# ScalarE's own silu in place of tanh and a VectorE product, for conv outputs, the gates z and two of eight FFN gates

**Profiler page.** One profiled execution on the slowest core, in us unless ns is written; L12 is line 12 of the kernel. 1 busy time (PEld: TensorE's weight loads), 2 busy tenths in 40 slices (PEclk: granted clock), 3 DMA queues, 4 the chain that ended last, 5 costly groups with the idle time before them and its releaser, 6 DMA issues.

```text
span 967.4 us, 16378 instructions
## 1 busy us (share of the span) xinstructions
PE 881.5 (91%) x6377; PEld 620.9 (64%) x6377; DVE 678.2 (70%) x999; ACT 579.8 (60%) x1084; POOL 430.3 (44%) x366
## 2 busy tenths in 40 slices
PE   1989989999899989999899989999989998999896
PEld 1478756676566855677566765667556675667554
DVE  6267477784878667795877848786676958678555
ACT  1474477636675385745777376754857456763682
POOL 4050663453527263272635545372632726254352
PEclk9999999999999999999999999999999999999998
DMA  4430000002000020001000020000200010000100
GB/s 143 144 140 1 22 1 2 1 0 67 1 1 1 1 66 1 1 2 54 12 2 1 1 66 1 1 1 3 65 1 1 1 45 1 1 1 1 45 1 22
DMA packets 18811, 22.34 MB, mean 23 GB/s; under 512 B 2384, under 2 KB 17840, under 8 KB 18352
## 3 DMA queue, kind: packets, MB, share of 16 engines
q1 hardware_dynamic: 18736, 21.32, 6.7%
HBM read 13.95 MB, written 7.36 MB: 22 GB/s over the span
## 4 chain that ended last, share of the span: by engine, by line
PE 68%; DVE 17%; issue 7%; ACT 5%; POOL 1%; DMA 0%; SPq 0%; DVEq 0%; ACTq 0%; POOLq 0%
PE ps L509 25%; PE ps L517 15%; PE ps L560 6%; DVE acc L1049 5%; PE ps L537 5%; PE ps L541 4%; PE ps L703 4%; DVE lm L373 2%; PE ps L469 2%; ACT lm L866 2%; PE ps L568 2%; ACT lm L868 2%; PE ps L711 2%; DVE inter L1072 1%; DVE y L1037 1%
## 5 line engine op out<-in xcount | busy, mean ns | idle before, releaser
L373 DVE TENSOR_TENSOR lm<-lm,gm 128x512 f32<-128x512 f32 x200 | 176.4, 885 | 118.7 <-ACT lm L868 118.5
L866 ACT ACTIVATE lm<-ps 128x512 f32<-128x512 f32 x256 | 151.7, 593 | 156.0 <-PE ps L541 155.2
L868 ACT ACTIVATE lm<-lm 128x512 f32<-128x512 f32 x256 | 161.6, 631 | 8.0
L1049 DVE SCALAR_TENSOR_TENSOR acc<-pre,cw,acc 128x512 f32<-128x512 f32 x144 | 151.1, 1049 | 9.3 <-ACT halo L821 9.2
L373 POOL TENSOR_TENSOR lm<-lm,gm 128x512 f32<-128x512 f32 x56 | 75.0, 1339 | 166.5 <-ACT lm L868 166.5
L560 PE MATMUL ps<-lm,xpad 128*32 128x128 f32 x2048 | 110.0, 290 | 23.9 <-DVE y L1037 15.3
L517 PE MATMUL ps<-wdn,inter 128*128 128x256 f32 x512 | 125.3, 388 | 0.0
L780 ACT ACTIVATE th<-ps 128x512 f32<-128x512 f32 x96 | 57.3, 597 | 92.7 <-PE ps L509 92.3
L509 PE MATMUL ps<-xnt_h,wgu_h 128*128 128x512 f32 x256 | 107.3, 419 | 5.3 <-DVE gz L1090 3.3
L541 PEld LDWEIGHTS ps<-a,sel 96*128 96x128 bf16 x1024 | 79.5, 98 | 42.8 <-issue 11.9
L537 PE MATMUL ps<-sel,a3n 96*128 96x512 bf16 x256 | 99.7, 390 | 5.8 <-DVE xpad L1030 5.8
(11 more groups left out here) (172 smaller groups left out, 1535.0 us busy)
## 6 DMA issues: line engine op xcount, KB each, us to landing
xin<-in_hidden_states SPq DMA_DIRECT2D x16, 256.0 KB, 3.9
res<-in_hidden_states SPq DMA_DIRECT2D x16, 256.0 KB, 3.1
out<-res SPq DMA_DIRECT2D x16, 256.0 KB, 2.5
spline_w<-wv SPq DMA_DIRECT2D x3, 1032.0 KB, 4.9
raw_in<-in_in_proj_w SPq DMA_DIRECT2D x1, 1376.0 KB, 7.1
gz<-spline_w SPq DMA_DIRECT2D x1, 1024.0 KB, 5.3
raw_in<-spline_w SPq DMA_DIRECT2D x1, 1024.0 KB, 5.3
wv<-spline_w SPq DMA_DIRECT2D x1, 1024.0 KB, 4.9
```

The lines of the kernel that those rows point to most:

```text
L373: return eng.tensor_tensor(slot, slot, gm[:, k // G, :].unsqueeze(1).broadcast_to([P, 4, P]), ALU.mult)
L866: nc.scalar.activation(slot, pseg[k % 2][:], ACT.Relu, scale=-1.0).then_inc(sm["seg_read"], 1)
L868: nc.scalar.activation(slot, slot, ACT.Exp, scale=-1.0).then_inc(sm["l_ready"], 1)
L1049: ins = V.scalar_tensor_tensor(a, pre[:, j % 2, :, k:k + ST_B], cw[:, j, k:k + 1], a, ALU.mult, ALU.add)
```

**Old kernel.**

- time, median of 3 runs: 971.46 us
- the profiled execution: its time, its span: 969.13 us, 967.4 us
- TensorE busy: 881.5 us (91%)
- VectorE busy: 678.2 us (70%)
- ScalarE busy: 579.8 us (60%)
- GpSimd busy: 430.3 us (44%)
- chain that ended last: TensorE 68%, VectorE 17%, issue 7%, ScalarE 5%

**Task.**

```python
xn = layernorm(x)                                  # x: 2 x 2048 x 256
gate, hBC, dt = split(xn @ in_proj_w.T)            # 512, 768, 32
hBC = silu(depthwise_conv4(hBC) + conv_b)          # conv outputs: x (512), B (128), C (128)
dt = clip(softplus(dt + dt_bias), 0, 100)
y = chunked_scan(xs * dt, exp(segment_sum(A * dt)), B, C) + D * xs
y = y * silu(gate)                                 # gate: z in the kernel
y = rmsnorm(y) * norm_w @ out_proj_w.T
ffn = (silu(xn @ gate_w.T) * (xn @ up_w.T)) @ down_w.T   # 1024 wide, weights from splines
return x + y + ffn
```

**Patch.** Silu is made by one ScalarE instruction, straight to `u` (conv outputs), to `gz` (the gates z) or to `th` (FFN gates 6 and 7); FFN gates 0 to 5 keep tanh and the product. For gates 6 and 7 VectorE then has one product (with `up`) in place of two. The banks of z and of gates 6 and 7 are freed by ScalarE's instruction; the waits that guarded `gz` and `u` move to ScalarE. The tails of ScalarE and VectorE are put in a new order. The factors of 0.5 and 0.25 become 1 or 4, and one small scaling of `D` is dropped.

```diff
@@ -71,12 +70,11 @@
 PE_TAIL = [("YD", 30), ("GU", 6), ("YD", 31), ("DN", 5), ("Z", 0), ("GU", 7), ("CB", 0), ("BT", 0), ("OUT", 0),
            ("Z", 1), ("DN", 6), ("Z", 2), ("OUT", 1), ("OUT", 2), ("DN", 7), ("SS", 0), ("ET", 0), ("Z", 3),
            ("DD", 0), ("OUT", 3), ("XT", 0)]
-ACT_TAIL = [("GT", 6), ("CT", 4), ("CT", 5), ("ZT", 0), ("CT", 0), ("GT", 7), ("SQ", 0),
-            ("SQ", 1), ("CT", 1), ("BT", 0), ("ZT", 1), ("SQ", 2), ("ZT", 2),
+ACT_TAIL = [("GT", 6), ("CT", 4), ("CT", 5), ("SQ", 0), ("ZT", 0), ("GT", 7), ("CT", 0),
+            ("SQ", 1), ("BT", 0), ("ZT", 1), ("CT", 1), ("SQ", 2), ("ZT", 2),
             ("CT", 2), ("SQ", 3), ("ET", 0), ("SS", 0), ("ZT", 3), ("CT", 3), ("DD", 0)]
-DVE_TAIL = [("GM", 6), ("YS", 0), ("C", 4), ("Y", 0), ("C", 5), ("Z", 0), ("C", 0), ("Y", 1), ("GM", 7),
-            ("CB", 0), ("Y", 2), ("C", 1), ("Z", 1), ("Y", 3), ("Z", 2), ("C", 2),
-            ("Z", 3), ("C", 3), ("FIN", 0), ("XT", 0)]
+DVE_TAIL = [("GM", 6), ("YS", 0), ("Y", 0), ("Y", 1), ("GM", 7), ("CB", 0), ("Y", 2), ("Y", 3), ("FIN", 0),
+            ("XT", 0)]
 SSD_PART = ("YD", "YS", "Y", "SQ", "OUT", "SS", "FIN")
 START_PART = ("CB", "BT", "DD", "ET", "XT")
...
@@ -110,6 +108,19 @@
 PJ_BANKS = {True: 2, False: 4}
 assert NPJ == len(PJ[False])
 BY_ACT = ("DT", "X")
+SILU_J = 6
+
+
+def by_silu(kind, j):
+
+    return kind == "Z" or kind == "GATE" and j >= SILU_J
+
+
+def freed_by(kind, j):
+
+    return "pj_act" if kind in BY_ACT else "gate_tanh" if by_silu(kind, j) else "pj_dve"
+
+
 def m_by_dve(k):
...
@@ -125,18 +136,20 @@
     return pj_index(B, kind, j) % PJ_BANKS[B]
-def pj_freed(B, upto, by_act):
-
-    return sum((k in BY_ACT) == by_act for k, _ in PJ[B][:upto + 1])
-
-
-N_ACT, N_DVE = pj_freed(True, NPJ - 1, True), pj_freed(True, NPJ - 1, False)
+def pj_freed(B, upto, by):
+
+    return sum(freed_by(k, i) == by for k, i in PJ[B][:upto + 1])
+
+
+N_ACT, N_DVE = pj_freed(True, NPJ - 1, "pj_act"), pj_freed(True, NPJ - 1, "pj_dve")
 def pj_count(s, B, kind, j):
-    by_act = kind in BY_ACT
-    return (N_ACT if by_act else N_DVE) * s + pj_freed(B, pj_index(B, kind, j), by_act)
+    by = freed_by(kind, j)
+    if by == "gate_tanh":
+        return tanh_made(s, B, kind, j)
+    return (N_ACT if by == "pj_act" else N_DVE) * s + pj_freed(B, pj_index(B, kind, j), by)
 def pj_made(s, B, kind, j):
...
@@ -326,7 +339,8 @@
             if kind == "down":
                 w = slice(a0, a0 + 2)
-                return wdn[:, w, :], None, ps[:, :].rearrange("p (a h) -> p a h", a=2), 0.5
+                scale = 0.5 if a0 < SILU_J else 1.0
+                return wdn[:, w, :], None, ps[:, :].rearrange("p (a h) -> p a h", a=2), scale
             o = (kind == "up") * FFN
             c = slice(o + a0 * P, o + a0 * P + n)
             return wgu_h[:, b0, c], wgu_l[:, b0, c], ps[:, 0:n], 1.0
...
@@ -495,10 +509,12 @@
                 n = pj_index(B, kind, j)
                 if n >= PJ_BANKS[B]:
                     before = PJ[B][n - PJ_BANKS[B]]
-                    pe.wait_ge(sm["pj_act" if before[0] in BY_ACT else "pj_dve"], pj_count(s, B, *before))
+                    pe.wait_ge(sm[freed_by(*before)], pj_count(s, B, *before))
                 elif B:
-                    pe.wait_ge(sm["pj_dve"], N_DVE * s)
+                    nb = PJ_BANKS[s > 1]
+                    before = [item for i, item in enumerate(PJ[s > 1]) if i % nb == n][-1]
+                    pe.wait_ge(sm[freed_by(*before)], pj_count(s - 1, s > 1, *before))
             def project(s, B, kind, j, w_h, w_l, c0, m):
                 pj_free(s, B, kind, j)
...
@@ -760,25 +776,16 @@
                         w_h, w_l, ps, scale = weight_parts(kind, parts, psum[W_BANKS[n % len(W_BANKS)]])
                         nc.scalar.activation(w_h, ps, ACT.Copy, scale=scale).then_inc(sm["w_high"], 1)
-            def tanh_slot(s, B, kind, j):
-
-                i = TANH[B].index((kind, j))
-                before = TANH[B][i - 2] if i >= 2 else None
-                if before is None:
-                    if B:
-                        act.wait_ge(sm["u_ready"], CB * s)
-                        act.wait_ge(sm["pj_dve"], N_DVE * s)
-                elif before[0] == "C":
-                    act.wait_ge(sm["u_ready"], u_made(s, B, before[1]))
-                else:
-                    act.wait_ge(sm["pj_dve"], pj_count(s, B, *before))
-                return th[:, i % 2, :]
-
-            def pj_tanh(s, B, kind, j):
-                act.wait_ge(sm["pj_done"], pj_made(s, B, kind, j))
-                slot = tanh_slot(s, B, kind, j)
-                nc.scalar.activation(slot, pj[pj_bank(B, kind, j)][:], ACT.Tanh,
-                                     scale=0.5).then_inc(sm["gate_tanh"], 1)
+            def pj_tanh(s, B, j):
+
+                act.wait_ge(sm["pj_done"], pj_made(s, B, "GATE", j))
+                if j >= 2:
+                    act.wait_ge(sm["pj_dve"], pj_count(s, B, "GATE", j - 2))
+                elif B:
+                    act.wait_ge(sm["pj_dve"], N_DVE * s)
+                silu = j >= SILU_J
+                nc.scalar.activation(th[:, j % 2, :], pj[pj_bank(B, "GATE", j)][:], ACT.Silu if silu else ACT.Tanh,
+                                     scale=1.0 if silu else 0.5).then_inc(sm["gate_tanh"], 1)
             def step(s, A, B, kind, j):
                 r = s - 1
...
@@ -821,20 +828,26 @@
                     nc.scalar.activation(halo[:, j], batches[:, :, ST_B - CONV_K + 1:],
                                          ACT.Copy).then_inc(sm["pj_act"], 1)
                 elif kind in ("GU", "GT"):
-                    pj_tanh(s, B, "GATE", j)
+                    pj_tanh(s, B, j)
                 elif kind in ("Z", "ZT"):
-                    pj_tanh(s, B, "Z", j)
+                    act.wait_ge(sm["pj_done"], pj_made(s, B, "Z", j))
+                    if B:
+                        act.wait_ge(sm["y_gated"], XB * r + j + 1)
+                    nc.scalar.activation(gz[:, j, :], pj[pj_bank(B, "Z", j)][:], ACT.Silu).then_inc(sm["gate_tanh"], 1)
                 elif kind in ("C", "CT"):
                     act.wait_ge(sm["tap_done"], CB * s + j + 1)
-                    slot = tanh_slot(s, B, "C", j)
-                    nc.scalar.activation(slot, acc[:, j, :], ACT.Tanh, scale=0.5).then_inc(sm["silu_tanh"], 1)
+                    if B and j < XB:
+                        act.wait_ge(sm["y_gated"], XB * r + j + 1)
+                    elif B:
+                        act.wait_ge(sm["y_off"], NQ * s)
+                    nc.scalar.activation(u[:, j, :], acc[:, j, :], ACT.Silu).then_inc(sm["u_ready"], 1)
                 elif kind == "SQ":
                     act.wait_ge(sm["y_gated"], XB * r + j + 1)
                     if j < 2:
                         act.wait_ge(sm["s_psum"], NQ * r + NQ)
                     elif A:
                         act.wait_ge(sm["u_ready"], u_made(s, B, XB + j - 2))
-                    nc.scalar.activation(square(j), y[:, j, :], ACT.Square, scale=0.5).then_inc(sm["sq_ready"], 1)
+                    nc.scalar.activation(square(j), y[:, j, :], ACT.Square).then_inc(sm["sq_ready"], 1)
                 elif kind == "SS":
                     act.wait_ge(sm["ss_psum"], r + 1)
                     nc.scalar.activation(ss_sb[:], pseg[0][:, 0:NQ], ACT.Copy).then_inc(sm["ss_ready"], 1)
...
@@ -1069,37 +1077,26 @@
                     if j >= 2 or B:
                         dve.wait_ge(sm["f_used"], FB * s + j - 1)
-                    V.scalar_tensor_tensor(inter[:, j % 2, :], th[:, TANH[B].index(("GATE", j)) % 2, :], 1.0,
-                                           pj[pj_bank(B, "GATE", j)][:], ALU.add,
-                                           ALU.mult).then_inc(sm["pj_dve"], 1)
-                    dve.wait_ge(sm["pj_dve"], pj_count(s, B, "GATE", j))
+                    gated = th[:, j % 2, :]
+                    if j < SILU_J:
+                        gated = inter[:, j % 2, :]
+                        V.scalar_tensor_tensor(gated, th[:, j % 2, :], 1.0, pj[pj_bank(B, "GATE", j)][:], ALU.add,
+                                               ALU.mult).then_inc(sm["pj_dve"], 1)
+                        dve.wait_ge(sm["pj_dve"], pj_count(s, B, "GATE", j))
                     dve.wait_ge(sm["pj_done"], pj_made(s, B, "UP", j))
-                    V.tensor_tensor(inter[:, j % 2, :], inter[:, j % 2, :], pj[pj_bank(B, "UP", j)][:],
+                    V.tensor_tensor(inter[:, j % 2, :], gated, pj[pj_bank(B, "UP", j)][:],
                                     ALU.mult).then_inc(sm["pj_dve"], 1)
                 elif kind == "CB":
                     dve.wait_ge(sm["g_psum"], s + 1)
-                    V.scalar_tensor_tensor(gm[:], pseg[0][:].rearrange("p (q l) -> p q l", q=NQ), 0.25,
+                    V.scalar_tensor_tensor(gm[:], pseg[0][:].rearrange("p (q l) -> p q l", q=NQ), 1.0,
                                            causal[:].unsqueeze(1).broadcast_to([P, NQ, P]),
```

(32 more changed lines are left out.)

**Estimate beforehand.** The prediction took TensorE to bound the kernel where the change acts. Loads at the bodies' starts (10.3 us) plus body 0 (2.5), less 4.8 gained, made 8 us slower: 979 us, range 970.5 to 986 us.

**After the run.** The changed kernel took 992.92 us, the median of 20 executions (974.88 to 995.20); the kernel before took 971.00 us, the median of 20 (968.44 to 975.28). The kernel is slower either way. The times lie in groups, and the mean granted clock goes with them: three executions took 974.88 to 975.23 us at a clock of 0.978 to 0.980, four 981.93 to 988.82 us at 0.969 to 0.974, and the 13 had 0.962 to 0.972. The profiled execution took 992.87 us, with a span of 991.1 us.

A forecast was written before the change was run, and what follows sets the result against it.

The forecast's parts named there:

- a load on the chain: Between Relu and Exp at each body's start: a 1.28 us table load delays the first projection, eight times, 10.3 us.
- The time of 979 us: Whole kernel: predicted time, 8 us slower, with chance 0.78 for slower by over 0.2%.
- The loads before the first silu: In each of seven tails: one 1.28 us load, expected to fall into ScalarE's idle time before gate 6.
- Nine further loads in body 0: Body 0, alternating tanh, Exp and silu: about nine loads, 11.5 us of ScalarE's time, 2 to 3 us counted.
- A gain of 3 to 6 us from the lighter VectorE: Mainly the tails: removed products end the 3.3 us wait for gz and bring work forward perhaps 0.2 us per tail.
- The strongest other side: Silu shares Exp and tanh's table or its loads hide: about 966 us; faster by over 0.2% had chance 0.13.

**Why the prediction was right, and what it left out.**

The main cause of the measured outcome is one table load in each body and the fall of TensorE's clock that goes with it. Silu is not in the table that holds Exp, so after a tail full of silus the next body must load Exp's table again, and it does so between the first Relu and the first Exp, on the way to the body's first projection. The kernel before, with one tiny silu added in ScalarE's idle time at the end of each body, so that this load comes back between Relu and Exp, went from 970.56 to 995.26 us; the changed kernel, with Exp's table loaded in that idle time instead, came down from 993.65 to 974.08 us.

- **Slower, by a load on the chain: right.** The prediction said that Relu, Exp, `xnt_h`, `xnt_l` and the first projection all move by 1.28 us in each body. TensorE's pause before the first projection of bodies 2 to 7 went from 0.30 to 1.59 us, its waits for `xnt_l` from 3.0 to 12.0 us. The Trainium skill (ScalarE: Activation LUTs, "What ACT_TABLE_LOAD costs") gives 1283 ns for a load and 1380 ns more for a drain. Every load in these traces takes 1283 ns, as it says; a drain on top is not to be seen, as the pause grew by 1.29 us and not by 2.66.
- **The time of 979 us: near the 980 us that the ratio of 1.0093 gives, by luck.** The prediction added 10.3 us for eight loads and 2.5 us for body 0, took off 4.8 us for a lighter VectorE, and put the clock behind a longer pause of TensorE at nothing, without a reason. But the median of the changed kernel's executions was 993 us: 13 of 20 took 992.81 to 995.20 us, three 974.88 to 975.23, four something between, and 980 us is about the mean of the lower seven. In the profiled execution (992.87 us) the granted clock fell to 0.50 at the start of all six later bodies, where the first projection took some 2.5 us in place of 1.64, and in each body again behind the wait for `y`. With the load kept and the pause filled by seven matmuls of no use, the clock stayed at 1.00 at the bodies' starts in the traced execution, which took 974.88 us, 18 us less; the median of four was 979.16 us. So in those executions most of the 22 us is the clock and what follows from it, and the load's own delay is the smaller part.
- **The loads before the first silu hide in idle time: right.** In the tail of body 5 the load runs from 662.43 to 663.71 us, and ScalarE then still waits 1.27 us for gate 6.
- **Nine further loads in body 0, 2 to 3 us: the count was wrong.** There are five, three ahead of silu and two ahead of Exp. Silu's table holds tanh as well: in body 0 silu writes `u` at 63.07 us and tanh writes `th` at 63.60 us without a load between. The Trainium skill (ScalarE: Activation LUTs, "Table sets: the hidden batching unit") puts tanh in the set with exp and in others; the trace agrees for Exp and Tanh, between which the kernel before has no load. From its first to its 204th matmul the changed kernel lost 1.73 us (0.97 us earlier, then 0.76 us later), a little under the 2 to 3 us.
- **A gain of 3 to 6 us from the lighter VectorE: it came in the tails and did not last.** VectorE's busy time fell by 58 us and TensorE's wait for `gz`, 3.3 us, went away; laid beside the kernel before, TensorE's matmuls gained some 0.73 us in each of the seven tails, 5 us in all. But with no table switch at all (every silu replaced by tanh) the changed order took 970.95 us, 1.0009 of the time before (0.9995 to 1.0023): TensorE waited longer for the first sum of `y` in the next body, 17.8 us in place of 15.3, and in the trace its clock fell to 0.50 behind that wait in five bodies in place of two. That the clock took the rest is a reading of one trace, and no run tests it.
- **The strongest other side, that silu shares the table or that its loads hide, some 966 us: not met, and it would have been 971 us.** The run without any switch is that case.

What stays open is what decides between the groups. Three executions of the changed kernel took 975 us with a mean clock like that of the kernel before; none of them was traced.

**What to carry to other kernels.**

A ScalarE function from another table costs one load on the way out and one on the way back, and the one on the way back lands in front of the next user of the old table: look whether that user starts a chain that TensorE waits for. Where it does, a tiny instruction of the old function, put where ScalarE is idle, moves the load there (here 993.65 to 974.08 us). And a pause of TensorE is to be priced with the clock that is granted behind it. A wait that is taken away in one place (here 0.73 us in each tail) is a gain only if no later wait takes it back: the kernel without any switch was no faster than before.

**What the runs showed of the hardware.**

- I had not expected a pause that grew from 0.30 to 1.59 us to take TensorE from 2.4 to 1.2 GHz. Already in the kernel before TensorE stood idle 0.70 us a little earlier, for `xpad`, and 0.30 us before the projection, and its clock stayed at 1.00; with 0.69 and 1.59 us it fell to 0.50. Seven matmuls of no use in the second pause kept it at 1.00. The length of the pause alone does not decide: ahead of body 1 the changed kernel's TensorE paused 2.45 us and its clock stayed at 1.00, while with the table preloaded it paused 1.86 us there and the clock fell.
- A load that the next silu needs was started before that silu's wait was over (load at 662.43 us, silu at 664.99 us), so a load in front of a waiting instruction can be free. Behind Relu there is no such wait.
